# Two-layer decoder block: first contexts in three key parts, softmax sums ahead of the next maximum, last stores waited for one stage later

### What is the reference?

```python
x = layernorm(x + L0_attn(x, Wq, bq, Wk, bk, Wv, bv, Wo, bo))        # x: 16 x 56 x 512, causal, 32 heads of 16
x = layernorm(x + L0_xattn(x, ctx_4096, ctx_4096, Wq, Wk, Wv, Wo))   # ctx: 16 x 1500 x 512, 8 key groups
x = layernorm(x + L0_ffn(x, gate, up, down, fc1, fc2, expert, gamma, beta))
x = layernorm(x + L1_attn(x, Wq, Wk, Wv, Wo))                         # rotary, causal
x = layernorm(x + L1_xattn(x, ctx_4096, ctx_4096, w_q, w_k, w_v, w_out, mask))
x = layernorm(x + L1_ffn(x, router_w, A, B))

def L0_attn(x):
    q, k, v = x @ Wq.T + bq, x @ Wk.T + bk, x @ Wv.T + bv             # split in heads
    scores = q @ k.T / 4;  scores = where(causal, scores, -inf)
    return (softmax(scores) @ v) @ Wo.T + bo
```

### What does the change do?

The first context's four chunks are loaded, split into halves, and released to PE in three parts of 500 keys each (12 loads of 128x500 in place of 4 of 128x1500). In layer 0's self attention the sums of strip r-1 stand ahead of the mask and maximum of strip r on DVE. The semaphores of the last stores of stages 1 and 3 live one stage longer; the SyncE wait for them moves from the end of the stage to the next stage, behind its first loads. Some buffers are allocated in another order.

```diff
     def setup_sync(self, sp):
         sp.dma_start(self.w32[:, :, :], wcols(self.io["wkv"])).then_inc(self.w_in, 16)
-        for k in range(KC):
-            self.load_chunk(sp, 0, k)
+        for part in range(PT):
+            cols = slice(part * NP, (part + 1) * NP)
+            for k in range(KC):
+                sp.dma_start(self.ctx32[:, k, cols], self.io["ctxT"][0, k * 128:(k + 1) * 128, cols]).then_inc(self.part_in[part][k], 16)
...
     def finish_sync(self, sp):
-        sp.wait_ge(self.k_out, 96 * B)
-        sp.wait_ge(self.v_out, 32 * B)
+        pass
...
             for m in range(self.NK):
                 yield 18 * u + m
-                if m == 0:
-                    pe.wait_ge(self.lo_done, KC * n + KC)
                 layer, part = m // PT, m % PT
+                if n == 0 and layer == 0:
+                    pe.wait_ge(self.lo_done, KC * (part + 1))
+                elif m == 0:
+                    pe.wait_ge(self.lo_done, self.FIRST + KC * n + KC)
...
-        for k in range(KC):
-            act.wait_ge(self.ctx_in[k], 16)
-            self.split_hi(0, 0, k)
+        for part in range(PT):
+            for k in range(KC):
+                act.wait_ge(self.part_in[part][k], 16)
+                self.split_hi(0, k, slice(part * NP, (part + 1) * NP))
...
-        for k in range(KC):
-            dve.wait_ge(self.hi_done, k + 1)
-            self.split_lo(0, k)
+        for part in range(PT):
+            for k in range(KC):
+                dve.wait_ge(self.hi_done, KC * part + k + 1)
+                self.split_lo(0, k, slice(part * NP, (part + 1) * NP))
...
     def finish_sync(self, sp):
-        sp.wait_ge(self.s["x_out"], 112 * TILES)
+        pass
...
         for r in range(5):
             yield at + 8 + r * self.pace
+            if r >= 1 and L0:
+                sums(r - 1)
             if r < 4:
                 mask_and_maximum(r)
-            if r >= 1:
+            if r >= 1 and not L0:
                 sums(r - 1)
...
+            for sem, count in fw.stores:
+                sp.wait_ge(sem, count)
             sp.wait_ge(m_red, NJ + JS + 1)
             maximum_out(0, 0)
             windows(window)
```

More of the change, by code:

```diff
@@ L38, in __init__ @@
         self.nc, self.ctx, self.tag, self.side, self.sems = nc, ctx, tag, side, []
+        self.stores = []
         ctx.callback(self.give_back)
@@ L124, with __init__ @@
     SPLITS = (7, 10, 13, 16)
-    def __init__(self, nc, a, io, scr):
+    def __init__(self, nc, a, io, scr, late):
         self.nc, self.io, self.scr = nc, io, scr
@@ L143, in __init__ @@
         self.ctx_in = [a.sem(f"ctx_in{k}") for k in range(KC)]
+        self.part_in = [[a.sem(f"part_in{p}_{k}") for k in range(KC)] for p in range(PT)]
         self.hi_done, self.lo_done = a.sem("hi_done"), a.sem("lo_done")
@@ L146, in __init__ @@
         self.v_ps, self.v_sb = a.sem("v_ps"), a.sem("v_sb")
-        self.k_out, self.v_out, self.ones = a.sem("k_out"), a.sem("v_out"), a.sem("ones")
+        self.k_out, self.v_out, self.ones = late.sem("k_out"), late.sem("v_out"), a.sem("ones")
+        late.stores += [(self.k_out, 96 * B), (self.v_out, 32 * B)]
         self.programs = {"sync": self.sync, "tensor": self.tensor, "scalar": self.scalar,
                          "vector": self.vector, "gpsimd": self.gpsimd}
+    FIRST = KC * (PT - 1)
     def load_chunk(self, sp, n, k):
@@ L163, in sync @@
             for k in range(KC):
-                sp.wait_ge(self.lo_done, k + 1)
+                sp.wait_ge(self.lo_done, self.FIRST + k + 1)
                 self.load_chunk(sp, 1, k)
@@ L175, in sync @@
                     yield 18 * u + slot + 1
-                    sp.wait_ge(self.lo_done, KC * (n + 1) + k + 1)
+                    sp.wait_ge(self.lo_done, self.FIRST + KC * (n + 1) + k + 1)
                     self.load_chunk(sp, n + 2, k)
@@ L217, in tensor, with split_hi @@
                 mm.then_inc(self.v_ps, 1)
-    def split_hi(self, n, u, k):
-        self.nc.scalar.activation(self.chi[u][:, k, :], self.ctx32[:, k, :], ACT.Copy).then_inc(self.hi_done, 1)
+    def split_hi(self, u, k, cols=slice(0, SK)):
+        self.nc.scalar.activation(self.chi[u][:, k, cols], self.ctx32[:, k, cols], ACT.Copy).then_inc(self.hi_done, 1)
     def setup_scalar(self, act):
@@ L259, in scalar, with split_lo @@
                         act.wait_ge(self.w_lo, KC)
[L260 to L265, removed]
+                    act.wait_ge(self.ctx_in[k], 16 * (n + 1))
+                    self.split_hi(1 - u, k)
+    def split_lo(self, u, k, cols=slice(0, SK)):
+        self.nc.vector.tensor_tensor(self.clo[u][:, k, cols], self.ctx32[:, k, cols], self.chi[u][:, k, cols],
                                      ALU.subtract).then_inc(self.lo_done, 1)
@@ L294, in vector @@
                 if not (is_last(self, i) and u == 1):
-                    dve.wait_ge(self.hi_done, KC * (n + 1) + k + 1)
+                    dve.wait_ge(self.hi_done, self.FIRST + KC * (n + 1) + k + 1)
                     self.split_lo(1 - u, k)
@@ L340, with __init__ @@
 class SelfAttention:
-    def __init__(self, nc, a, io, scr, layer, lag, x_src=None, x_tile=None, x_ready=None):
+    def __init__(self, nc, a, io, scr, layer, lag, late, x_src=None, x_tile=None, x_ready=None):
         self.nc, self.scr, self.layer, self.lag = nc, scr, layer, lag
@@ L365, in __init__ @@
         self.KT = KT = 4 if L0 else 1
+        self.x1 = a.sb("x1", [128, D])
+        self.qhi, self.qlo = a.sb("qhi", [128, 512], F16), a.sb("qlo", [128, 512], F16)
         self.wq = a.sb("wq", [128, KC, NQ])
@@ L412, in __init__ @@
         self.attT = a.sb("attT", [128, KC, 128])
-        self.y, self.x1 = a.sb("y", [128, D]), a.sb("x1", [128, D])
+        self.y = a.sb("y", [128, D])
         self.q32 = self.y if layer == 0 else a.sb("q32", [128, 512])
-        self.qhi, self.qlo = a.sb("qhi", [128, 512], F16), a.sb("qlo", [128, 512], F16)
         self.pad = a.sb("pad", [1, 1])
@@ L429, in __init__ @@
                  "chain_back", "xr_sb", "keep_ps", "keep_sb", "sin_sb", "rot_ps"]
-        self.s = {n: a.sem(n) for n in names}
+        self.s = {n: late.sem(n) if n == "x_out" else a.sem(n) for n in names}
+        late.stores.append((self.s["x_out"], 112 * TILES))
         self.x_ready, self.x_count = (self.s["x_in"], 16) if x_src is not None else (x_ready, 1)
@@ L819, in __init__ @@
     def __init__(self, nc, a, io, scr, layer):
-        self.io, self.scr, self.layer, self.masked = io, scr, layer, layer == 1
+        self.io, self.scr, self.layer, self.masked, self.stores = io, scr, layer, layer == 1, a.stores
         masked = self.masked
@@ L1311, in _, with context_and_self_attention, after_cross_and_self_attention @@
         run_rounds(pool, "gpsimd", parts, rounds)
-def context_and_self_attention(nc, io, scr, fw):
+def context_and_self_attention(nc, io, scr, fw, late):
     with ExitStack() as ctx:
-        kv = ContextProjection(nc, Arena(nc, ctx, "kv", "right"), io, scr)
-        sa = SelfAttention(nc, Arena(nc, ctx, "sa0", "right"), io, scr, 0, 0, x_src=(io["x"], io["xT"]))
+        kv = ContextProjection(nc, Arena(nc, ctx, "kv", "right"), io, scr, late)
+        sa = SelfAttention(nc, Arena(nc, ctx, "sa0", "right"), io, scr, 0, 0, late, x_src=(io["x"], io["xT"]))
         fw.k_ready, fw.q_ready = (kv.k_out, 96), (sa.s["x_out"], 112)
         woven_phase(nc, ctx, [kv, sa, fw], TILES)
-def after_cross_and_self_attention(nc, io, scr, ff, fw):
+def after_cross_and_self_attention(nc, io, scr, ff, fw, late):
     with ExitStack() as ctx:
         ff.take_banks(Arena(nc, ctx, "ff0"))
-        sa = SelfAttention(nc, Arena(nc, ctx, "sa1", "right"), io, scr, 1, 1, x_tile=ff.x2[0], x_ready=ff.s["x2_sb"])
+        sa = SelfAttention(nc, Arena(nc, ctx, "sa1", "right"), io, scr, 1, 1, late, x_tile=ff.x2[0], x_ready=ff.s["x2_sb"])
         ff.x2_used = sa.s["xr_sb"]
@@ L1764, in decoder_kernel @@
     with ExitStack() as left, ExitStack() as right:
-        fw = FirstWindow(nc, Arena(nc, left, "fw0", "left"), io, scr, 0)
-        context_and_self_attention(nc, io, scr, fw)
+        late = Arena(nc, left, "fw0", "left")
+        fw = FirstWindow(nc, late, io, scr, 0)
+        context_and_self_attention(nc, io, scr, fw, late)
         ff = AfterCross(nc, Arena(nc, right, "ff0", "right"), io, scr, 0, 1, None)
@@ L1769, in decoder_kernel @@
         left.close()
-        fw = FirstWindow(nc, Arena(nc, left, "fw1", "left"), io, scr, 1)
-        after_cross_and_self_attention(nc, io, scr, ff, fw)
+        late = Arena(nc, left, "fw1", "left")
+        fw = FirstWindow(nc, late, io, scr, 1)
+        after_cross_and_self_attention(nc, io, scr, ff, fw, late)
         right.close()
```

### What does the profiler show before the change?

How to read it: one execution, slowest core, us unless ns; L and a number is a source line. 1 busy time by engine, 2 the same in 40 slices (tenths; PEclk the granted TensorE clock), 3 DMA queues, 4 the chain that set the end, 5 groups by cost and what they waited for, 6 DMA issues and landing times. The chain is left out here.

```text
span 2323.3 us, 53274 instructions
## 1 busy us (share of the span) xinstructions
PE 2123.4 (91%) x22522; PEld 1243.5 (54%) x22522; DVE 1477.9 (64%) x2223; ACT 1132.1 (49%) x2351; POOL 53.5 (2%) x109
## 2 busy tenths in 40 slices
PE   7999999999997899999996999998599999999977
PEld 4667666667675233333334677666335555555543
DVE  4553543543542899999952666665478787877636
ACT  3433433433432488888880122221147777777731
POOL 0000000000000000000000000000000000000000
PEclk9999999999999699999997999999779999999987
DMA  7664654555443344445312221110233434243110
GB/s 262 232 151 150 214 175 137 187 172 174 158 147 109 80 94 106 127 104 132 86 33 80 44 61 24 26 20 13 49 61 71 99 72 81 56 96 88 41 38 32
DMA packets 149807, 236.92 MB, mean 102 GB/s; under 512 B 77482, under 2 KB 91618, under 8 KB 149570
## 3 DMA queue, kind: packets, MB, share of 16 engines
q1 hardware_dynamic: 149570, 233.53, 37.2%
HBM read 151.50 MB, written 79.07 MB: 99 GB/s over the span
## 5 line engine op out<-in xcount | busy, mean ns | idle before, releaser
L1633 ACT ACTIVATE xa_p<-xa_sps 128x448 f32<-128x448 f32 (+1 forms) x1536 | 751.5, 542 | 268.8 <-PE xa_sps L1561 252.8
L1657 DVE TENSOR_REDUCE xa_mxp<-xa_mps 128x2 f32<-128x1000 f32 (+1 forms) x704 | 779.5, 1146 | 161.5 <-PE xa_mps L1508 126.9
L1547 PE MATMUL xa_ops<-xa_p,xa_v 128*32 128x224 f32 (+1 forms) x4608 | 317.5, 363 | 3.7 <-issue 0.4
L215 PE MATMUL kv_vps<-kv_whi,kv_chi 128*128 128x256 f16 (+1 forms) x768 | 212.3, 276 | 0.7 <-ACT kv_vout L251 0.4
L215 PE MATMUL kv_vps<-kv_wlo,kv_chi 128*128 128x256 f16 (+1 forms) x768 | 211.9, 276 | 0.0
L215 PE MATMUL kv_vps<-kv_whi,kv_clo 128*128 128x256 f16 (+1 forms) x768 | 211.8, 276 | 0.0
L289 DVE SCALAR_TENSOR_TENSOR kv_klo<-kv_kps,kv_khi 128x500 f16<-128x500 f32 x96 | 65.0, 678 | 219.4 <-ACT kv_khi L242 219.4
L1561 PE MATMUL xa_sps<-xa_qst,xa_kst 50*128 50x224 f16 (+3 forms) x1536 | 177.6, 262 | 10.1 <-ACT xa_p L1633 7.9
L1561 PE MATMUL xa_sps<-fw_qst,fw_kst 50*128 50x224 f16 (+3 forms) x1536 | 180.6, 265 | 3.5 <-ACT xa_p L1633 3.3
L242 ACT ACTIVATE kv_khi<-kv_kps 128x500 f16<-128x500 f32 x96 | 56.4, 587 | 250.6 <-PE kv_kps L205 249.5
L1508 PE MATMUL xa_mps<-fw_kst,fw_qst 48*128 48x500 f16 (+3 forms) x768 | 143.9, 410 | 37.0 <-PEq L43 26.4
(11 more groups left out here) (172 smaller groups left out, 2642.0 us busy)
## 6 DMA issues: line engine op xcount, KB each, us to landing
kv_ctx<-in_ctxT SPq DMA_DIRECT2D x64, 750.0 KB, 8.8
scr_v<-kv_vout SPq DMA_DIRECT2D x32, 824.0 KB, 5.8
scr_k<-kv_khi SPq DMA_DIRECT2D x64, 375.0 KB
xa_v<-scr_v SPq DMA_DIRECT2D x24, 824.0 KB, 4.9
scr_k<-kv_klo SPq DMA_DIRECT2D x32, 375.0 KB
fw_kst<-scr_k SPq DMA_DIRECT2D x32, 281.2 KB, 4.8
xa_kst<-scr_k SPq DMA_DIRECT2D x32, 281.2 KB, 4.4
fw_kst<-scr_k SPq DMA_DIRECT2D x16, 562.5 KB, 6.1
```

Source lines behind the costliest of these rows:

```text
L215: mm = pe.matmul(self.vps[m % self.NB][0:rows, 0:256], c[:, k, m * CH:m * CH + rows], w[:, k, 256:512], start=(t == 0 and k == 0), stop=(t ...
L1547: mm = pe.matmul(ops[32 * c:32 * c + 32, 0:QG], v[u][0:n, (k * G + 4 * h + c) * VS:(k * G + 4 * h + c) * VS + 32], p[0:n, unit % PR, s * Q ...
L1633: nc.scalar.activation(p[0:rows, n % PR, :], sps[n % SR][0:rows, 0:QP], ACT.Exp).then_inc(p_sb, 1)
L1657: return nc.vector.tensor_reduce(dst, src, AX.X, ALU.max)
```

### How long did it take before?

| | before |
|---|---|
| median of three runs | 2322.26 us |
| the profiled execution's own time | 2325.24 us |
| its span | 2323.3 us |
| PE, DVE, ACT busy share of the span | 91%, 64%, 49% |
| stage 1, PE busy from 620 to 680 us | 60.0 of 60 us |
| DVE busy, ACT busy, 620 to 680 us | 19.2 us, 18.8 us |
| stage 1: last store's issue ends, stage 2's first load issued | 750.63, 756.30 us |
| stage 3: last store's issue ends, stage 4's first matmul | 1668.76, 1675.01 us |

### What happened to the run time?

Change in run time: +1.1%.

| | before | after |
|---|---|---|
| median of four runs each | 2322.76 us | 2347.11 us |
| lowest and highest | 2317.29, 2327.99 us | 2343.48, 2352.42 us |
| span of the profiled execution | 2323.3 us | 2348.4 us |
| stage 1: PE's first matmul to the last store's issue | 733.4 us | 773.4 us |
| stage 1: last store's issue to stage 2's first load | 5.7 us | 2.4 us |

The changed kernel is slower: the ratio of the times is 1.0112, with a 95% interval of 1.009 to 1.0134, and the medians differ by 24.4 us. The spans differ by 25.1 us, and the two traces place them: the first matmul 5.2 us earlier, stage 1 behind it 40.0 us longer, the two seams 3.3 and 3.1 us shorter, stages 2 and 3 between them together 2.6 us and the rest 0.7 us shorter. Only stage 1 lost.

What follows compares the result with a forecast made beforehand. The prediction took the stage 1 chain of lower half, maximum, exponential and upper half on DVE and ACT to set PE's pace. 2322 + 27 (moved sums) - 4.5 (start) - 6 (seams) gave about 2338 us, range 2318 to 2352.

Steps and rivals of the forecast that it cites:

- The sums stand inside the chain, and the fourth half comes 3.2 us later: Stage 1, DVE/ACT chain: sums ahead of the maximum delay strips 1 and 2 by 1.63 us each, fourth lower half 3.2 us.
- The transposes' wait goes, but PE then waits for evictions and halves: Stage 1, PE: the 22.0 us wait for sums goes; PE waits instead for late value evictions and finally the halves.
- The counter-argument of the forecast: Stage 1: with enough ACT slack, about 24 us of transposes' wait goes, time near 2288 us; chance of over 0.5% faster 0.12.
- The third sum holds the first key eviction and costs about 0.3 us a round: Stage 1, ACT: strip 3's maximum comes a third sum later, holding the first key eviction, about 0.3 us more.
- 3.2 to 3.7 us a round, some +27 us: Stage 1: total loss from the moved sums over eight rounds; the second context of a round gives nothing back.
- The gains: Start: PE begins near 12.5 us, not 17.19, -4.5 us; two stage seams: 3 us less each, -6 us.

### Why was the prediction right, and where it was off?

Forecast were 2338 us in a range of 2318 to 2352 us, and a slower kernel; the median came out at 2347.11 us, 1.0112 times the time before (1.009 to 1.0134).

**The main cause of the measured outcome** is the order of the sums. While the projection of the contexts runs on PE in stage 1, every round also holds a chain of steps on DVE and ACT: DVE writes the lower f16 half of a context chunk and then the maximum of a strip of self attention, ACT the exponential of that strip, a value eviction and the upper half of the next chunk, and on that waits the next lower half. The fourth lower half sets when PE may begin the second context of the round. The change puts 1.63 us of softmax sums between lower half and maximum, for two strips ahead of the fourth half. With only that order put back the kernel took 2313.85 us, 0.9964 of the time before the change; with only that order changed in the kernel before it took 2357.78 us, 1.0163 of it. The lower halves went from 6.08 us apart to 7.64 us.

**"The sums stand inside the chain, and the fourth half comes 3.2 us later": right.** Measured were 3.1 us a round: the round grew from 90.08 us to 93.2 us wherever the first key job of the second context kept its full clock. When the same sums were put ahead of the lower half, into the gap in which DVE waits for ACT, the halves stayed 6.08 us apart and the kernel took 2312.89 us.

**"The transposes' wait goes, but PE then waits for evictions and halves": right.** PE's transposes of a strip wait for its sums. That wait fell from 22.0 us before (40 to 672 us) to 3.4 us after (40 to 700 us), seven rounds each, while the waits for value evictions grew from 0.4 us to 32.6 us and those for the halves from 3.5 us to 8.9 us. The counter-argument of the forecast, a kernel near 2288 us because a wait of 24 us is simply gone, has its answer in the kernel with the sums in the gap: the transposes waited no more, and stage 1 still took 733.9 us. The chain of halves was the limit, and the wait only the place at which PE spent its slack.

The Trainium skill, Perfetto Trace Analysis, section Optimizing Scalar/DVE Operations, speaks of Scalar and Vector that are not saturated and yet cause bubbles on other engines. This case's trace has such bubbles: over three steps of the chain before the change (590.85 to 609.09 us) DVE was busy for 14.1 of 18.2 us and ACT for 9.2 us, over the whole round for 41.5 and 33.0 of 90.1 us, and still their chain set the pace. (From 620 to 680 us, where PE is busy for 60.0 of 60 us, it has no wait at all; the chain's waits lie outside that stretch.) The section's advice there is to break instructions up. The change did so, with the loads and PE's waits, for the first context alone, whose first matmul came 5.2 us earlier; on the chain it was not tried.

**"The third sum holds the first key eviction and costs about 0.3 us a round": not seen.** With the sums ahead for the last strip's maximum alone, most rounds took 90.08 us, as without.

**The step that fell short is the size of the loss, "3.2 to 3.7 us a round, some +27 us".** In the profiled execution stage 1 grew by 40.0 us. The sum held only the chain, which alone is worth some 23 us of stage 1: 755.7 and 757.1 us in the two kernels with full clock in every round, 732.3 to 733.9 us with the halves 6.08 us apart. It left out PE's clock. PE's waits over seven rounds grew from 25.9 us to 44.9 us, and with them the second context's first key job took 4.92 us in place of 2.53 us, at 1.2 GHz (granted 0.51) where it ran at 2.4 GHz before. That is 2.4 us more in each round in which it happens, and rounds of 95.3 to 95.6 us. It happened in seven of the eight rounds of this execution, and in two of eight in the traced execution of the kernel with only the sums moved, whose stage 1 took 760.3 us. In five of the other six the clock fell earlier, in value jobs that had slack, and cost nothing; so it did before the change (0.59 from 603 to 605 us, 1.00 in the first key job behind). Over the whole of stage 1 the granted clock was 0.99 before the change and 0.97 after it.

With PE kept busy in its pauses by added matmuls it was 1.00 and all rounds took 93.2 us. Added to the changed kernel they shortened stage 1 by 17.7 us, added to the kernel with only the sums moved by 3.2 us: so much this term is in a trace. The medians gained less, 4 us (2342.84 us) and nothing (2358.07 us beside 2357.78 us), in part because a pause of 4.7 us appeared on PE in stage 3, where one round took 6.6 us more. The share of the clock in the median is therefore open. That the moved sums cost 34 to 38 us in the medians (0.9964 against 1.0112, and 1.0163 alone), beyond the 23 us of the chain, leaves 11 to 15 us, of which the clock may be the larger part; that is argued, not shown. The forecast's range reached 2352 us and so held an outcome for part of which its sum had no term; one of the four executions, 2352.42 us, lay just beyond it.

The Trainium skill, Perfetto Trace Analysis, section Matmul Optimizations, says: "The matmul engine dynamically scales power based on utilization, so it's important that matmuls execute back-to-back in batches." The trace agrees in that the clock fell to half behind two pauses of 2.33 us, stayed there through a third of 1.35 us and the first key job, and was full where the pauses were filled down to 0.6 and 0.7 us.

**The gains: right in size, in the traces.** Forecast were 4.5 us at the start and 3 us at each of two seams, from the last store's issue of stages 1 and 3 to the next stage's first load. The traces show 5.2 us (first matmul at 12.03 in place of 17.19 us) and 3.3 and 3.1 us, 11.6 us in all. In the runs all of it together was worth 8 us (5 to 11): 0.9964 (0.9951 to 0.9977) with the sums put back.

### What carries over to other kernels?

A wait of PE names what PE stood at, not what sets the pace: ask whether the chain behind the next wait would move, too. Here a loop of two engines with equal spacing (6.08 us, to the hundredth) was the sign, and work in its gap was free where the same work inside it cost nearly its full length each time round (1.56 of 1.63 us). Moving a step ahead is free only if it goes into the idle time of its engine and not ahead of a step that another engine waits for; here it won nothing even then, since the step did not set the pace. And where PE's pauses grow, count the half clock behind them as a cost of its own, which comes and goes with where it falls.

### What did the runs show of the hardware?

- The same code gave rounds of 93.2 us and of 95.4 us within one execution, by whether the fall to 1.2 GHz lay on value jobs with slack or on the first key job. The kernel with only the sums moved had the widest spread of all, 2352.16 to 2367.46 us in four runs.
- In all the kernels the executions with the lower mean granted clock tended to be the longer ones: 2318.62 us at 0.962 and 2326.52 us at 0.956 for the kernel before, 2352.16 us at 0.955 and 2367.46 us at 0.948 for the one with only the sums moved. That mean is over the whole launch and does not say in which stage the clock was low.
- 40 more matmuls in each round of stage 1 brought a pause of 4.7 us on PE more than 600 us later, in stage 3, for which the profile names no releaser, in both kernels that had them, ahead of matmuls of the same layer, and in stage 3 of none of the six others. The kernel with the sums in the gap had one of 2.2 us without a releaser in stage 1. The traces hint at the loading of PE's instructions: in both long pauses one 16 KB packet of the DMA queue that the profile calls "instruction" was moved (at 1401.9 us in a pause that ended at 1404.26 us, and at 1413.3 us in one that ended at 1415.61 us), and these two kernels have 180 packets in it where the others have 177. That it was the cause is a guess; it was not tried.
